# The expert stage of a decoder layer: weights rounded ahead of rows, and a bias addition moved between two subtractions

## What was changed

In `ffn` of ScalarE, `upper_weights` comes ahead of `upper_rows`. In `ffn` of VectorE the order becomes `rest_weights`, the bias addition (now `biased`), `rest_rows`, and the rest of `result`. In TensorE's `hidden` the second and third pass change places, and each waits for its low part at its first use. The steps of the second tile table are spread over the VectorE bodies of tiles 7 to 11.

```diff
 # ScalarE
                 if i + 1 < NF:
+                    upper_weights(i + 1)
                     upper_rows(i + 1)
-                    upper_weights(i + 1)
 # VectorE
-            def result(i):
-                q = i % RING
+            def biased(i):
                 dve.wait_ge(f_y_ps, i + 1)
                 dve.wait_ge(f_y_done, count(TB * i - TB))
                 nc.vector.tensor_tensor(f_yb[:, i % 2], ...
+            def result(i):
+                q = i % RING
                 dve.wait_ge(y_routed[q], 16 * TB * (i // RING))
...
             def ffn(i):
                 if i + 1 < NF:
+                    rest_weights(i + 1)
+                if i:
+                    biased(i - 1)
+                if i + 1 < NF:
                     rest_rows(i + 1)
-                    rest_weights(i + 1)
                 if i:
                     result(i - 1)
...
             keep_counts(2)
+            ffn(8)
             count_tiles(2)
             then(nc.vector.tensor_tensor(list_len[:, 3], ...
-            ffn(8)
+            ffn(9)
             list_rows(1, 4)
-            ffn(9)
+            ffn(10)
             tile_rows(1, LISTS)
+            ffn(11)
             tile_table(1)
-            for i in range(10, NF + 6):
+            for i in range(12, NF + 6):
                 if i < NF:
                     ffn(i)
                 if i == NF:
+                    biased(NF - 1)
                     result(NF - 1)
 # TensorE, hidden
                 pe.wait_ge(f_xT_hi_done, i + 1)
-                pe.wait_ge(f_xT_lo_done, i + 1)
                 pe.wait_ge(f_w1_hi_done, i + 1)
-                pe.wait_ge(f_w1_lo_done, i + 1)
...
                     nc.tensor.matmul(h, f_w1_hi[:, i % 2, part], f_xT_hi[:, i % 2], start=True, stop=False)
-                    nc.tensor.matmul(h, f_w1_hi[:, i % 2, part], f_xT_lo[:, i % 2], start=False, stop=False)
-                    done = nc.tensor.matmul(h, f_w1_lo[:, i % 2, part], f_xT_hi[:, i % 2], start=False, stop=True)
+                    if c == 0:
+                        pe.wait_ge(f_w1_lo_done, i + 1)
+                    nc.tensor.matmul(h, f_w1_lo[:, i % 2, part], f_xT_hi[:, i % 2], start=False, stop=False)
+                    if c == 0:
+                        pe.wait_ge(f_xT_lo_done, i + 1)
+                    done = nc.tensor.matmul(h, f_w1_hi[:, i % 2, part], f_xT_lo[:, i % 2], start=False, stop=True)
```

## What the kernel has to compute

```python
probs = softmax(x @ Wg + bg); keep the 2 largest of 8, scaled to sum 1
h = gelu(einsum('bsd,edf->besf', x, W1) + b1)       # 128 -> 512
y = einsum('besf,efd->besd', h, W2) + b2            # 512 -> 128
out = layernorm(x + einsum('bse,besd->bsd', probs, y))
```

## Baseline

| | before |
|---|---|
| time, median of 3 (lowest to highest) | 1443.15 us (1439.3 to 1445.73) |
| profiled execution: time, span | 1446.45 us, 1444.3 us |
| TensorE busy (PE) | 1382.8 us (96%) |
| ScalarE busy (ACT) | 1171.3 us (81%) |
| VectorE busy (DVE) | 1038.3 us (72%) |
| GpSimd busy (POOL) | 1000.1 us (69%) |
| 1200 to 1250 us: PE, DVE, ACT, POOL busy | 46.84, 25.84, 31.48, 24.45 us |
| 1200 to 1250 us: DMA share, granted clock | 0.74, 1.00 |

### Profiler output for the unedited kernel

How to read it: one execution, slowest core, us unless ns; L and a number is a source line. 1 busy time by engine, 2 the same in 40 slices (tenths; PEclk the granted TensorE clock), 3 DMA queues, 4 the chain that set the end, 5 groups by cost and what they waited for, 6 DMA issues and landing times.

```text
span 1444.3 us, 37673 instructions
## 1 busy us (share of the span) xinstructions
PE 1382.8 (96%) x10833; PEld 1302.3 (90%) x10833; DVE 1038.3 (72%) x3702; ACT 1171.3 (81%) x4154; POOL 1000.1 (69%) x1543
## 2 busy tenths in 40 slices
PE   5799999999999999999999999999999989999996
PEld 4699999999999999999999999999998879988993
DVE  4566888887888887888888888787766655445664
ACT  2579999989998989998888999988987666666765
POOL 4445777777777777777777777777755554456775
PEclk9999999999999999999999999999999989999998
DMA  3211111211111211111211111127101557777894
GB/s 97 56 39 38 46 46 49 63 46 48 46 46 51 61 46 48 46 47 48 59 49 46 48 46 48 52 58 130 37 9 63 162 168 224 221 233 235 292 292 150
DMA packets 130962, 129.65 MB, mean 90 GB/s; under 512 B 11810, under 2 KB 115112, under 8 KB 130760
## 3 DMA queue, kind: packets, MB, share of 16 engines
q1 hardware_dynamic: 114328, 106.84, 26.1%
q0 software_dynamic: 8832, 16.94, 3.5%
q10 hardware_dynamic: 7600, 3.48, 0.8%
HBM read 70.83 MB, written 57.30 MB: 89 GB/s over the span
## 4 chain that ended last, share of the span: by engine, by line
PE 75%; DVE 9%; another core or an unknown queue 5%; issue 4%; ACT 3%; POOL 2%; DMA 1%; DVEq 0%; SPq 0%; ACTq 0%; POOLq 0%
PE ps_s L1633 15%; PE ps_o L1649 14%; PE ps_pT L1659 7%; PE ps_u L1688 4%; PE ps_u L1689 4%; PE ps_u L1690 4%; PE ps_t L1673 4%; PE ps_t L1670 4%; PE ps_t L1671 4%; DVE score_lo L1156 2%; ACT probs L815 2%; PE ps_t L1891 1%; PE ps_o L1891 1%; DVE wqT L1489 1%
## 5 line engine op out<-in xcount | busy, mean ns | idle before, releaser
L815 ACT ACTIVATE probs<-ps_s,neg_max 128x128 f32<-128x128 f32 x1024 | 362.7, 366 | 114.4 <-DVE neg_max L1167 114.1
L550 POOL TENSOR_TENSOR probs_n<-probs,inv_sum 128x512 f32<-128x512 f32 x256 | 267.2, 1044 | 93.8 <-DVE inv_sum L1173 91.5
L1633 PE MATMUL ps_s<-kvT,u_sb 128*128 128x128 f32 x2048 | 275.7, 278 | 0.1
L1649 PE MATMUL ps_o<-value_w,tT 128*128 128x128 f32 x2048 | 260.0, 275 | 1.1 <-ACT tT L833 1.0
L1633 PEld LDWEIGHTS ps_s<-kvT,u_sb 128*128 128x128 f32 x2048 | 254.3, 192 | 6.8 <-ACT u_sb L807 0.4
L1649 PEld LDWEIGHTS ps_o<-value_w,tT 128*128 128x128 f32 x2048 | 244.0, 192 | 1.7 <-ACT tT L833 1.4
L1178 DVE TENSOR_TENSOR pT_lo<-ps_pT,pT_hi 128x512 fp32r<-128x512 f32 x256 | 175.0, 684 | 64.9 <-ACT pT_hi L824 64.0
L694 POOL DMA_INDIRECT y_rows<-wvT,f_x x142 | 142.9, 1007 | 106.1 <-DVE wvT L1496 76.3
L563 POOL DMA_INDIRECT x_rows<-routed,pos_i x128 | 139.2, 1087 | 101.1 <-issue 93.3
L815 ACT ACTIVATION_READ_ACCUMULATOR probs<-ps_s,neg_max 128x1 f32 x1024 | 207.8, 203 | 0.0
L1167 DVE TENSOR_REDUCE neg_max<-ps_s 128x4 f32<-128x512 f32 x256 | 177.0, 691 | 34.1 <-PE ps_s L1633 25.9
(11 more groups left out here) (290 smaller groups left out, 3623.5 us busy)
## 6 DMA issues: line engine op xcount, KB each, us to landing
u_sb<-in_expert_w SPq DMA_DIRECT2D x71, 578.0 KB
x_rows<-pad_row SPq DMA_DIRECT2D x66, 520.0 KB, 4.8
f_x<-x_rows SPq DMA_DIRECT2D x71, 130.0 KB
tT<-y_rows SPq DMA_DIRECT2D x16, 512.0 KB
x_raw<-in_x SPq DMA_DIRECT2D x64, 64.0 KB, 1.7
c_raw<-in_ctx_in SPq DMA_DIRECT2D x64, 64.0 KB, 2.0
out<-value_w ACTq DMA_DIRECT2D x12, 256.0 KB, 2.5
y_rows<-wvT,f_x POOLq DMA_INDIRECT x142
```

Source lines behind the costliest of these rows:

```text
L550: nc.gpsimd.tensor_tensor(probs_n[:, sl], probs[:, sl], inv_sum[:, sl, :].rearrange("p (u o) -> p u o", o=1).to_broadcast([P, UP, P]), ALU ...
L815: last = nc.scalar.activation(probs[:, sl, j], ps_s[sl][:, j * P:(j + 1) * P], ACT.Exp, bias=neg_max[:, sl, j:j + 1], accum_out=sums[:, sl ...
L1633: last = nc.tensor.matmul(ps_s[sl][:, j * P:(j + 1) * P], u_sb[:, c // 2, BT * p + b, h:h + 2].rearrange("p h s -> p (h s)"), kvT[:, c, 2 ...
L1649: last = nc.tensor.matmul(ps_o[:, 0:D], tT[:, (p + 1) % 2, h], value_w[:, h], start=(h == 0), stop=(h == H - 1))
```

## Forecast, written ahead of the run

TensorE was taken to set the expert stage's pace: 3.42 us plus about 1.1 of standstill, 0.68 us above 3.84 in each of 71 tiles, 48 us less 3, gave 1488 us (1464 to 1516 in 8 cases of 10).

## Measured

New time over old: 1.0473, so slower.

| | before | after |
|---|---|---|
| time, median | 1443.49 us (1439.3 to 1445.73, 4 runs) | 1508.09 us (1507.18 to 1509.64, 4 runs) |
| ratio, 95% interval | 1 | 1.0473 (1.0436 to 1.0510) |
| span of the profiled execution | 1444.3 us | 1505.8 us |
| VectorE's waits for the result, by the trace, 1197 to 1400 us before, 1197 to 1450 us after | 65.2 us in 19 from a signal that the trace gives to no instruction, 8.7 us in 5 from TensorE's result | 148.7 us in 51, all from TensorE's result |

A forecast was written before the change was run, and what follows sets the result against it.

The forecast's parts named there:

- this chain: On VectorE the bias addition awaits TensorE's result, then rows i+1 are subtracted, then TensorE's next transposes run, in series each tile.
- a standstill of TensorE: Between result and next transposes: 0.20, the addition's 0.42, the subtraction's 0.42 and some 0.1 of signalling, about 1.1 us.
- 0.68 us more in each of 71 tiles: Expert stage: a tile takes about 4.5 us instead of 3.84, together 48 us.
- less 3 for waits in the first tiles: First tiles: other waits there can absorb some of the standstill, so 3 us comes off the 48.
- the hidden matmuls' wait for the subtraction of the weights: TensorE, one gap in two tiles: most of the difference between 3.84 and 3.42 us a tile, taken away by the change.
- the other side: Addition never awaited, only the removed gap counts: 0.42 us in each of 71 tiles, near 1413 us; faster-by-over-0.5% chance 0.08.
- the link: Transposed rows' buffer: TensorE's transposition of rows i+2 needs the buffer that the subtraction of rows i+1 reads.

## Looking back

### Why the prediction was right

**The cause.** The kernel is slower because the bias addition stands ahead of the subtraction of the rows on VectorE. The addition can start only when TensorE has made the result, its last work in a tile, and TensorE's next work, the transposes of new rows, can start only when that subtraction has read the single buffer of transposed rows. Work that ran side by side now runs in turn. Runs show it from both sides: with the rows put back ahead of the addition, and all else as changed, the kernel took 1442.83 us, as before (ratio 1.0009); with VectorE's new order alone in the kernel before it took 1511.49 us. With the same new order, but the addition of a result one tile older, so that it is hardly awaited, it took 1455.16 us (ratio 1.0097). The prediction named this chain and forecast 1488 us (1464 to 1516); measured were 1508.09.

**A step was too small.** The prediction gave each tile a standstill of TensorE of about 1.1 us, and 4.5 us in all. The standstill, from when TensorE would have gone on to when it did, is 1259.34 - (1256.17 + 1.78) = 1.39 us, 1.78 us being the step from a result to the transposes right behind it, as before; and the pace is 4.89. Term by term for one tile: the addition starts 2.27 us after the result (1.98 had been read from one tile of the kernel before, which was a short one; another of before takes 2.28, from 1335.95 to 1338.23); the subtraction starts 0.34 us behind the addition (0.42 had been taken, but the two overlap) and ends 0.41 later; the transposes follow 0.15 us after its end (0.1 had been put in without a row to show it); and the hidden matmuls start 0.24 us after the transposes, where the tile that had been read shows 0.14 and the one behind it 0.23. So the handing over from engine to engine was taken too short, above all that out of TensorE.

**The sum over the tiles.** The forecast was 0.68 us more in each of 71 tiles, 48 us, less 3 for waits in the first tiles that absorb some. The 69 steps between the first and the last result cost 66.3 us. In the last 56 of them a tile took 3.86 us before, much as the prediction had read it (3.84), and 4.89 after: 1.03 us more, so the term that was mis-sized is the tile after the change. The first 13 steps grew by only 0.66 us each, which is 4.9 us less than 13 times 1.03, where 3 had been taken off. What lies ahead of the first result and behind the last gave back another 4.9 us, which the prediction did not have and which hid a little of the miss.

**The removed wait brought nothing.** The prediction had the hidden matmuls' wait for the subtraction of the weights fall away. It did: the trace after has no such wait. It also put the 0.42 us that a tile of the kernel before takes above 3.42 down mostly to that wait, and priced the other side at 1413 us, this gap saved in each of 71 tiles if the addition were never awaited. That was wrong. With all of the change kept but the subtraction of rows back ahead of the addition, the weights are awaited no more, and the time is that of before. That kernel runs 15 tiles at 3.42 us, and then falls back to 3.86, with TensorE waiting for the rows in place of the weights (11.7 us in 18 waits from 1197 to 1400 us). By the trace, the weights were only the last of several things that came late together, since in these tiles the result reached VectorE late (taken up 3.86 us after its start, where 1.98 us is enough); no run tested this by itself.

**ScalarE, the passes and the table.** The prediction gave the other parts of the change no cost: the weights ahead of the rows on ScalarE, the exchanged passes of the hidden matmuls and the later steps of the tile table. Together they have none that can be measured: with all of them kept, and VectorE's subtraction of rows back ahead of the addition, the ratio to before is 1.0009 (0.9987 to 1.0032). They were not run one by one.

**The buffer was named as the link, and it is one of two.** With a second buffer for the transposed rows from tile 13 on, and VectorE's new order kept, the kernel took 1478.67 us, 29.4 less than the changed one. What is left comes from the same subtraction, for which the hidden matmuls wait as well, in their third pass (36.6 us in 53 waits from 1203 to 1447 us). The Trainium skill, Perfetto Trace Analysis, section Optimization Strategy, says that a bubble that repeats on the engine that should be saturated can mean that there is too little buffer space for the next tile. The trace agrees in part: the bubble of 1.2 us came back in every tile, and the second buffer brought the tiles behind it from 4.89 to 4.36 us, about half of the 1.03 us lost in each, while VectorE's old order of rows and addition brought back all of it.

### What to carry to other kernels

Before an operation is moved up in an engine's order, ask what it waits for and who waits for what then stands behind it. If both are the same engine, the two run in turn, and each tile pays the whole way there and back, hand-overs included (here 1.39 us for two operations of 0.42). An addition that frees a buffer soon is worth nothing at the head of the queue if its input is the last thing made in a tile; leave it behind, or take the input of the tile before (here 1442.83 and 1455.16 us, the second with longer waits for GpSimd further on). And a wait that looks like the limit may only be the last of several that come late for one reason: with this one removed, the next took its place and the time stayed.

### What the runs showed of the hardware

Some signals out of TensorE reach the other engines far behind the ends that the trace models. In the kernel before, three lines from 1251 to 1259.5 us (TensorE, ScalarE, VectorE):

```profile
1252.69 0.38 PE L1758 MATMUL ps_u<-ident,f_x 128*128 128x128 f32 x2
```

```profile
1254.79 0.38 ACT L855 ACTIVATE lT_hi<-ps_u 128x256 fp32r<-128x256 f32 x1 [2.15 <-remote]
```

```profile
1254.75 0.42 DVE L1489 TENSOR_TENSOR wqT<-ps_o,u_sb 128x256 f32<-128x256 f32 x1 [3.62 <-remote]
```

The transposes end at 1253.07 by the trace, and ScalarE, idle, takes them up 1.7 us later. The result that started at 1250.90 is taken up after 3.85 us, where the changed kernel needs 2.27. In both places the trace names no instruction as the releaser ("remote"), though by the code both engines wait there only for TensorE and for their own earlier work; the two come free within 0.04 us of each other. VectorE's waits for the result add up, from 1197 to 1400 us, in the kernel before and in the changed one with the subtraction of rows put back ahead of the addition:

```profile
DVE wqT L1489 <- remote: 65.2, 19, 3.7
DVE wqT L1489 <- PE ps_o L1891: 6.4, 4, 2.7
DVE wqT L1489 <- PE ps_t L1891: 2.3, 1, 2.3
```

```profile
DVE wqT L1488 <- remote: 38.5, 12, 3.7
DVE wqT L1488 <- PE ps_o L1898: 20.5, 12, 2.8
DVE wqT L1488 <- PE ps_t L1898: 11.9, 8, 2.5
```

In the changed kernel, in which TensorE pauses in each tile, no wait of this kind is left from 1197 to 1450 us. With the rows put back, TensorE ran 15 tiles without a pause and the result was taken up after 1.98 us in 14 of them, so running without a pause is not enough to bring the late signals on. Whether TensorE really ends so late, or only its signals do, and what starts it, stays open; no run was made for it.

TensorE's matmul busy share overstates its use here: it is 47.44 of 50 us, 95%, from 1250 to 1300 us before, in a stretch where tiles take 3.84 us though they can take 3.42, which is 89% of it. The Trainium skill, Perfetto Trace Analysis, section Identifying the Most-Contended Engine, says that the matmul busy share is a poor measure, and to look at the share of the weight loads and at the arithmetic rate instead. The trace agrees for the weight loads: they take 45.22 of the 50 us before, 90%, and 35.70 after, 71%, where 3.42 of 4.89 us is 70% and the matmuls show 75%. With the rows put back, from 1195.4 to 1243.3 us, where tiles come at 3.42 us, both are busy throughout (47.90 of 47.90 us).
